# Later pick, earlier row bounds and x work one group later in a fused graph-attention and LSTM kernel

## The chip, the cores and the metric

The kernel runs on one core of a Trainium2 chip. The metric is the device time of one execution in microseconds (us). The engines have their own instruction queues, which are worked in order: TensorE (PE in the profile, PEld its weight loads), VectorE (DVE), ScalarE (ACT), GpSimd (POOL) and SyncE (SP, which here only issues transfers). They are tied together by counting semaphores.

## The reference, cut to what matters

```python
h = layernorm(x)                          # x: 8192 x 256, adj: 8192 x 8192
Wh = h @ W
e = leaky_relu(Wh @ a[:256] + (Wh @ a[256:]).T, 0.2)
e = where(adj > 0, e, -9e15)
x = x + elu(softmax(e, axis=1) @ Wh)      # graph attention

z = layernorm(x)                          # one LSTM sequence of 8192 rows, batch 1
xp = z @ W_ih.T + b_ih + b_hh
for t in range(8192):                     # the scan
    i, f, g, o = split(xp[t] + h @ W_hh.T)
    c = sigmoid(f) * c + sigmoid(i) * tanh(g)
    h = sigmoid(o) * tanh(c);  hs[t] = h
pick = argmax(hs @ W_lin.T + b_lin, -1)   # 0 or 1 for each row
w = pick * hs;  inc = cumsum(w)
out = x + 2 * hs + (inc - w) * fw_att + (inc[-1] - inc) * bw_att
```

The LSTM is computed on 128 stretches of 64 rows side by side. Each stretch first runs over the last 32 rows of the one before it to find its starting state (the warm rows), and a test at the end repeats the scan where that was not exact.

## The kernel before, in words

The 8192 rows are worked in 64 tiles of 128. Tile n holds row l of each of the 128 stretches, so that its 128 rows are also one step of the 128 side-by-side LSTM scans. The first 32 tiles are the warm rows, then one tile changes over, and then come the main tiles, in which output is also made. A last stage repeats the final 32 steps with the true states, and then the output is scaled and written.

A tile is a strip of the adjacency matrix, 128 x 8192 float32 (4 MB), in `raw[:, u]`, with two buffers by turns (u). SyncE loads it as four row sets g (`load`, L480), each in four transfers of 256 KB, as soon as the fourth transpose of the tile two before has emptied the buffer (`sp.wait_ge(turned, ...)`). For each row set ScalarE turns the adjacency into a mask (`mask`, L628) and VectorE combines it with the column term and takes the row maximum (`guard`, L740, 128 x 2048). After the four guards, `spread_tops` (L746), a small product on TensorE (`top_across`, L942) and `bounds` (six operations on 128 x 4 numbers, L751 to L763) give the row bounds that the exponentials need.

The exponentials are made by quarters c of the columns, each in two halves h: four ScalarE activations (`exponentials`, L638 and L642) and one VectorE maximum (`merge`, L770, 128 x 1024). A transpose of VectorE (`turn_blocks`, L777, 128 x 2048, two buffers `turnd`) follows each quarter, and TensorE multiplies it with `wh` in four groups of `some` (L935; a group is four matmuls, eight instructions in the profile). So a tile has 16 groups on TensorE, j = 0 to 15.

Between these, each engine's `turn(n, ...)` places the work of the tile before, m = n - 1: `divide` (L796 to L803), `elu` on ScalarE, `normalise` and `normalised` (L810 to L824), the power on GpSimd (`finish_rstd`, L539), `x_turned` (L948 on TensorE, L653 on ScalarE), `x_product` (L956), `inputs` (L660), `h_product` (L965), `gate_values`, `new_cell`, `cell_out`, `new_state` (L842), `h_turned` and `logits` (L980). In the main tiles `pick` (L848 to L852) takes the decision of the step before and adds to the running sum `S2`. GpSimd makes the output's base: `forward_part` (L564, L568), `backward_part` (L575, L577), `store_base` (L582) and `forward_weight` (L556), and stores x and the projection with `finish_x` (L534) and `finish_in` (L547).

So the order is written out by hand for every engine, and while tile n is merged in its quarters 2 and 3, tile n+1 is masked and guarded; its first two quarters are exponentiated at the end of turn n.

Of the kernel before, what the change touches and what calls it, by code (L numbers as in the profile page):

```python
# [41 lines left out]
SETS = 4  # L42
WIDE = 257
NONE_AT = -1e20
WARM = 32
# [3 lines left out]
def adj_ffn_kernel(nc, x, adj, w_gnn, a_pair, w_ih_t, w_hh_t, b_ih, b_hh, w_lin_t, b_lin, fw, bw, out):  # L49
    N = x.shape[0]  # L50
    L = N // P
# [17 lines left out]
    with ExitStack() as ctx:  # L69
# [363 lines left out]
        masked, guarded = sem("masked"), sem("guarded")  # L433
# [16 lines left out]
        TOPS = 6  # L450

        def at(n, per, k):

            return n * per + k
# [22 lines left out]
        with nc.Block() as block:  # L477
# [37 lines left out]
            @block.gpsimd  # L515
            def _(pool):

                pool.sem_inc(x1_free, 1)
                pool.sem_inc(x1_added, 1)
                pool.sem_inc(base_ready, 1)  # L520
                pool.sem_inc(gate_act, 1)
                pool.sem_inc(hT_ready, 1)
                pool.sem_inc(picked, 3)

                nc.gpsimd.memset(shift[:, :], 1.0).then_inc(shift_made, 1)
                pool.wait_ge(shift_made, 1)
                nc.gpsimd.affine_select(out=shift[:, :], in_=shift[:, :], compare_op=ALU.is_equal, fill=0.0,
                                        base=1, pattern=[[-1, P]], channel_multiplier=1).then_inc(shift_made, 1)

                def finish_x(m, position):  # L530

                    pool.wait_ge(fin, at(m, FIN, 9))
                    hold(pool)
                    pool.dma_start(x1_dram[:, bass.ds(position, 1), :].rearrange("k o d -> k (o d)"), x1[:, :]).then_inc(x1_stored, 16)  # L534

                def finish_rstd(m):

                    pool.wait_ge(fin, at(m, FIN, 12))
                    nc.gpsimd.tensor_tensor(RSTD, VE, MHALF, ALU.pow).then_inc(rstd_ready, 1)  # L539

                def finish_in(m, position):

                    pool.wait_ge(x1_stored, at(m, 16, 16))
                    pool.sem_inc(x1_free, 1)
                    pool.wait_ge(in_ready, at(m, 1, 1))
                    hold(pool)
                    pool.dma_start(xp_dram[:, bass.ds(position, 1), :].rearrange("k o g -> k (o g)"), xp[:, :]).then_inc(in_stored, 16)  # L547

                def forward_weight(n, mm, u, more):

                    pool.wait_ge(picked, at(mm, 3, 3))
                    if not (isinstance(mm, int) and mm == 0):
                        pool.wait_ge(base_ready, at(mm, 1, 1))
                    if more >= 1:
                        pool.wait_ge(bound_step, at(n, TOPS, 2 * TOPS))
                    nc.gpsimd.tensor_tensor(w3[:, :], S2[:, u, :], fb[:, 0, :], ALU.mult).then_inc(part_a, 1)  # L556

                def forward_part(mm):

                    if not (isinstance(mm, int) and mm == 0):  # L560
                        pool.wait_ge(base_stored, at(mm, 16, 0))
                    pool.wait_ge(h_ready, at(mm, 1, WARM + 1))
                    pool.wait_ge(fin, at(mm, FIN, FIN * (WARM + 1) + 7))
                    nc.gpsimd.tensor_tensor(base[:, :], x1[:, :], h2[:, :], ALU.add).then_inc(x1_added, 1)  # L564
                    pool.wait_ge(x1_added, at(mm, 1, 2))
                    hold(pool)
                    pool.wait_ge(part_a, at(mm, 3, 1))
                    nc.gpsimd.tensor_tensor(base[:, :], base[:, :], w3[:, :], ALU.add).then_inc(part_a, 1)  # L568

                def backward_part(n, mm, u, more):  # L570
                    pool.wait_ge(picked, at(mm, 3, 6))
                    pool.wait_ge(part_a, at(mm, 3, 2))
                    if more >= 1:
                        pool.wait_ge(guarded, at(n, SETS, SETS + 3))
                    nc.gpsimd.tensor_tensor(w3[:, :], S2[:, 1 - u, :], fb[:, 1, :], ALU.mult).then_inc(part_a, 1)  # L575
                    pool.wait_ge(part_a, at(mm, 3, 3))
                    nc.gpsimd.tensor_tensor(base[:, :], base[:, :], w3[:, :], ALU.subtract).then_inc(base_ready, 1)  # L577

                def store_base(mm, position):
                    pool.wait_ge(base_ready, at(mm, 1, 2))  # L580
                    hold(pool)
                    pool.dma_start(base_dram[:, bass.ds(position, 1), :].rearrange("k o d -> k (o d)"), base[:, :]).then_inc(base_stored, 16)  # L582

                def turn(n, u, more, prev, late):
                    if prev:
                        m = n - 1
                        mm = m - WARM if prev == "main" else None
                        position = m - WARM if prev == "main" else m + OFF
                        if late:
                            forward_part(mm - 1)  # L590
                        finish_rstd(m)
                        finish_x(m, position)
                        if late:
                            backward_part(n, mm - 1, u, more)
                            store_base(mm - 1, position - 1)
                        finish_in(m, position)
                        if mm is not None:
                            forward_weight(n, mm, 1 - u, more)

                for _ in tiles(pool, turn):  # L600
                    pass
                forward_part(L - 2 - WARM)
                finish_rstd(L - 1)
                finish_x(L - 1, OFF - 1)
                backward_part(L, L - 2 - WARM, 0, 0)
                store_base(L - 2 - WARM, OFF - 2)
                finish_in(L - 1, OFF - 1)
                forward_weight(L, L - 1 - WARM, 1, 0)
                pool.wait_ge(base_stored, 16 * (L - 1 - WARM))
                pool.wait_ge(h_ready, L)  # L610
                nc.gpsimd.tensor_tensor(base[:, :], x1[:, :], h2[:, :], ALU.add).then_inc(x1_added, 1)
                pool.wait_ge(x1_added, L - WARM + 1)
                hold(pool)
                pool.wait_ge(part_a, 3 * (L - 1 - WARM) + 1)
                nc.gpsimd.tensor_tensor(base[:, :], base[:, :], w3[:, :], ALU.add).then_inc(part_a, 1)
                backward_part(L, L - 1 - WARM, 1, 0)
                store_base(L - 1 - WARM, OFF - 1)
                pool.wait_ge(base_stored, 16 * OFF)
                pool.wait_ge(x1_stored, 16 * L)
                pool.wait_ge(in_stored, 16 * L)  # L620
# [111 lines left out]
            def _(dve):  # L732
# [33 lines left out]
                def merge(n, u, c, h):  # L766

                    dve.wait_ge(e_ready, at(n, 2 * QC, 2 * c + h + 1))
                    both = raw[:, u, 2 * h:2 * h + 2, c * W:(c + 1) * W]
                    v.tensor_tensor(both, ex[:, h, :, :], both, ALU.max).then_inc(merged, 1)  # L770
# [84 lines left out]
                def turn(n, u, more, prev, late):  # L855
# [9 lines left out]
                        guard(n + 1, 1 - u, 1)  # L865
                    if prev:
                        normalised(m)
                    if late:
                        pick(mm - 1, u)
                    merge(n, u, 2, 0)  # L870
                    merge(n, u, 2, 1)
                    if more >= 1:
# [4 lines left out]
                        guard(n + 1, 1 - u, 3)  # L877
                        spread_tops(n + 1, 1 - u)
                    merge(n, u, 3, 0)
                    merge(n, u, 3, 1)  # L880
                    if more >= 1:
                        bounds(n + 1, 1 - u)

                    turn_blocks(n, u, 3)
                    if more >= 1:
                        merge(n + 1, 1 - u, 0, 0)
# [42 lines left out]
            def _(pe):  # L929
# [53 lines left out]
                def turn(n, u, more, prev, late):  # L983
                    m = n - 1
                    mm = m - WARM if prev == "main" else None
                    for j in range(16):
                        some(n, u, j // 4, j % 4)
                        if prev and j == 5:
                            x_turned(m)
                        if prev and j == 6:  # L990
                            x_product(m, 0)
                            x_product(m, 1)
                        if more and j == 8:
                            top_across(n + 1)
                        if prev and j == 9:
                            if isinstance(n, int) and n == WARM + 1:
                                pe.wait_ge(shifted_h, 1)
                            h_product(m)
                        if prev and j == 14:
                            h_turned(m, mm)  # L1000
                        if prev and j == 15 and mm is not None:
                            logits(m, mm)
# [404 lines left out]
```

## Time and profile before

| what | value |
|---|---|
| median of 3 runs | 2824.76 us (2821.55 to 2826.83) |
| profiled execution, its own time | 2824.41 us |
| its span, first to last instruction | 2822.7 us |
| PE, PEld busy | 2617.1 us (93%), 1980.5 us (70%) |
| DVE busy | 2345.8 us (83%) |
| ACT busy | 2094.0 us (74%) |
| POOL busy | 430.2 us (15%) |
| HBM traffic | 131 GB/s over the span |

The busy times are means over stages that differ: a setup of some 190 us, the 64 tiles to about 2560 us, and the last stage. A change inside a tile has to be read inside a tile. What a tile costs is how long the same instruction takes to come round again.

### The profile page before, as it was taken

To read this page: it belongs to the slowest core of one execution; us is meant where nothing else is said; L and a number is where in the kernel's file an instruction comes from. 1 tells how busy PE (TensorE), PEld (TensorE's weight loads), DVE (VectorE), ACT (ScalarE), POOL (GpSimd) and SP (SyncE) were. 2 spreads that over 40 slices of the span, in tenths; PEclk is the share of its full clock that TensorE was granted. 3 is DMA by queue.
4 is the path that set the end of the run, shared out by engine and by line. 5 is a ranking of instruction groups with operands and counts; after the bars stand their busy time and mean duration, and the time that the engine had idled before them with its cause. 6 is when DMAs were issued, how large, how long until landed. Compare 5 with 4: busy or idle time off the path is not lost. (4 is left out here: it accounts for less than half of the span.)

```text
span 2822.7 us, 40400 instructions
## 1 busy us (share of the span) xinstructions
PE 2617.1 (93%) x10904; PEld 1980.5 (70%) x10904; DVE 2345.8 (83%) x3392; ACT 2094.0 (74%) x3107; POOL 430.2 (15%) x634
## 2 busy tenths in 40 slices
PE   4679999999999999999999999999999999987993
PEld 3557777777777777777777777777777777764661
DVE  4589999999999999999899999998999989853444
ACT  2578888888888888888888888888888888832331
POOL 3400000000000000000111111111111111213552
PEclk9989999999999999999999999999999999998996
DMA  9135555555555555555555555555555555512334
GB/s 264 40 75 142 141 141 141 139 134 132 133 132 133 133 134 137 141 134 141 142 144 134 129 130 129 141 136 145 145 134 129 130 129 138 138 60 77 115 122 134
DMA packets 106915, 370.58 MB, mean 131 GB/s; under 512 B 24448, under 2 KB 57728, under 8 KB 73984
## 3 DMA queue, kind: packets, MB, share of 16 engines
q1 hardware_dynamic: 91104, 320.09, 47.3%
q0 software_dynamic: 13824, 46.15, 4.2%
q10 hardware_dynamic: 1952, 3.94, 0.5%
q8 instruction: 14, 0.23, 0.0%
q14 instruction: 21, 0.17, 0.0%
HBM read 315.49 MB, written 54.59 MB: 131 GB/s over the span
## 5 line engine op out<-in xcount | busy, mean ns | idle before, releaser
L935 PE MATMUL ps_o<-wh,turnd 128*128 128x257 f32 x8192 | 1848.6, 381 | 14.8 <-DVE turnd L777 14.6
L935 PEld LDWEIGHTS ps_o<-wh,turnd 128*128 128x128 f32 x8192 | 1536.2, 190 | 287.7 <-issue 60.3
L638 ACT ACTIVATE ex<-raw,small 128x512 f32<-128x512 f32 x1024 | 677.4, 709 | 280.6 <-DVE small L763 280.4
L770 DVE TENSOR_TENSOR raw<-ex,raw 128x1024 f32<-128x1024 f32 x512 | 613.1, 1218 | 124.2 <-ACT raw L642 118.3
L642 ACT ACTIVATE raw<-raw,small 128x512 f32<-128x512 f32 x1024 | 676.2, 708 | 0.0
L740 DVE CUSTOM_DVE_ANT_0 raw<-t_sb,raw 128x2048 f32<-128x2048 f32 x256 | 583.5, 2280 | 61.0 <-ACT raw L628 54.2
L777 DVE STREAM_TRANSPOSE turnd<-raw 128x2048 f32<-128x2048 f32 x256 | 589.8, 2304 | 1.6 <-PE ps_o L935 1.6
L628 ACT ACTIVATE raw<-raw,small 128x2048 f32<-128x2048 f32 x256 | 503.7, 1992 | 72.4 <-DMA raw<-adj 59.8
L956 PE MATMUL ps_g<-wih,xnT 128*128 128x512 f32 x512 | 238.9, 610 | 31.8 <-ACT xnT L653 31.5
L965 PE MATMUL ps_g<-whh,hT 128*128 128x512 f32 x512 | 230.2, 592 | 1.2 <-ACT xp L660 1.2
L956 PEld LDWEIGHTS ps_g<-wih,xnT 128*128 128x128 f32 x512 | 93.0, 191 | 150.2 <-issue 93.2
L539 POOL TENSOR_TENSOR small<-small 128x1 f32<-128x1 f32 x64 | 44.2, 691 | 906.3 <-DVE small L819 906.3
L965 PEld LDWEIGHTS ps_g<-whh,hT 128*128 128x128 f32 x512 | 96.9, 189 | 97.5 <-issue 91.9
L564 POOL TENSOR_TENSOR base<-x,h 128x256 f32<-128x256 f32 x31 | 22.7, 732 | 522.8 <-DVE w1b L803 522.8
L547 POOL DMA_DIRECT2D xp_dram<-xp x64 | 34.4, 538 | 386.5 <-ACT xp L660 381.9
L664 ACT ACTIVATE gates<-ps_g 128x1024 f32<-128x1024 f32 x64 | 64.1, 1002 | 11.3 <-PE ps_g L965 11.3
L648 ACT ACTIVATE w<-w 128x256 f32<-128x256 f32 x64 | 26.6, 416 | 61.8 <-DVE w L801 61.8
L1143 DVE SCALAR_TENSOR_TENSOR w1b<-xp,c 128x256 f32<-128x256 f32 x32 | 13.6, 425 | 70.1 <-ACT xp L1120 70.1
L397 PE MATMUL ps_o<-turnd,raw 128*128 128x258 f32 x256 | 71.5, 404 | 0.0
L660 ACT COPY xp<-ps_g 128x1024 f32<-128x1024 f32 x64 | 63.5, 992 | 6.1 <-PE ps_g L956 6.1
L388 PE MATMUL ps_t<-ident,raw 128*128 128x128 f32 x128 | 25.8, 286 | 41.9 <-DVE raw L315 41.9
L315 DVE TENSOR_SCALAR raw<-wh,raw 128x256 f32 (+1 forms) x64 | 28.7, 451 | 37.0 <-PE ps_t L388 33.1
(172 smaller groups left out, 1800.0 us busy)
## 6 DMA issues: line engine op xcount, KB each, us to landing
raw<-adj SPq DMA_DIRECT2D x1024, 256.0 KB, 8.7
xp_dram<-xp POOLq DMA_DIRECT2D x64, 512.0 KB, 2.9
raw<-xp_dram SPq DMA_DIRECT2D x32, 512.0 KB, 3.5
wh<-x SPq DMA_DIRECT2D x32, 256.0 KB, 10.3
x_in<-x SPq DMA_DIRECT2D x64, 128.0 KB, 5.7
x_dram<-x POOLq DMA_DIRECT2D x64, 128.0 KB, 2.0
out<-wh SPq DMA_DIRECT2D x8, 1024.0 KB, 7.8
base_dram<-base POOLq DMA_DIRECT2D x32, 128.0 KB, 2.0
```

The costliest lines, as they stand in the source:

```text
L397: last = nc.tensor.matmul(ps_o[u][:, 0:WX], hnT[:, u, k, :], w_sb[:, k, :], start=k == 0, stop=k == KD - 1)
L628: nc.scalar.activation(raw[:, u, g, :], raw[:, u, g, :], ACT.Relu, bias=BIG, scale=-1e38).then_inc(masked, 1)
L638: nc.scalar.activation(ex[:, h, g % 2, :], raw[:, u, g, c * W:(c + 1) * W], ACT.Exp, bias=BOUND1[u][:, g:g + 1], scale=1.0)
L642: last = nc.scalar.activation(piece, piece, ACT.Exp, bias=BOUND2[u][:, g:g + 1], scale=SLOPE)
L660: nc.scalar.copy(xp[:, :], ps_gg[:, :]).then_inc(in_ready, 1)
L664: nc.scalar.activation(gates[:, :], ps_gg[:, :], ACT.Tanh).then_inc(gate_act, 1)
L740: v.tensor_tensor_reduce(out=piece, in0=t_sb[:, :], in1=piece, scale=1.0, scalar=NONE_AT, op0=ALU.subtract, op1=ALU.max, accum_out=gm[:, u ...
L770: v.tensor_tensor(both, ex[:, h, :, :], both, ALU.max).then_inc(merged, 1)
L777: v.transpose(turnd[:, c % 2, :].rearrange("p (b g i) -> p g b i", g=SETS, i=R), quarter(u, c).rearrange("p g (b i) -> p g b i", i=R)).the ...
L935: last = nc.tensor.matmul(ps_o[u][:, 0:D + 1], turnd[:, c % 2, b * P:(b + 1) * P], wh[:, c * BQ + b, 0:D + 1], start=c == 0 and b == 0, st ...
L956: last = nc.tensor.matmul(ps_g[h], xnT[:, k, :], wih[:, k, h * HALF:(h + 1) * HALF], start=k == 0, stop=k == KD - 1)
L965: last = nc.tensor.matmul(ps_g[h], hT[:, k, :], whh[:, k, h * HALF:(h + 1) * HALF], start=False, stop=k == KD - 1, skip_group_check=True)
```

## The change

Four edits, all of them in the order of work or in what an operation waits for. No arithmetic is added or taken away.

```diff
@@ GpSimd, forward_weight
                     if more >= 1:
-                        pool.wait_ge(bound_step, at(n, TOPS, 2 * TOPS))
+                        pool.wait_ge(cell, at(n, 3, 0))
                     nc.gpsimd.tensor_tensor(w3[:, :], S2[:, u, :], fb[:, 0, :], ALU.mult).then_inc(part_a, 1)
@@ GpSimd, backward_part
-                def backward_part(n, mm, u, more):
+                def backward_part(mm, u):
+
                     pool.wait_ge(picked, at(mm, 3, 6))
                     pool.wait_ge(part_a, at(mm, 3, 2))
-                    if more >= 1:
-                        pool.wait_ge(guarded, at(n, SETS, SETS + 3))
                     nc.gpsimd.tensor_tensor(w3[:, :], S2[:, 1 - u, :], fb[:, 1, :], ALU.mult).then_inc(part_a, 1)
@@ GpSimd, turn
                         finish_x(m, position)
+                        finish_in(m, position)
                         if late:
-                            backward_part(n, mm - 1, u, more)
+                            backward_part(mm - 1, u)
                             store_base(mm - 1, position - 1)
-                        finish_in(m, position)
@@ VectorE, turn
                     if prev:
                         normalised(m)
-                    if late:
-                        pick(mm - 1, u)
                     merge(n, u, 2, 0)
                     merge(n, u, 2, 1)
@@ VectorE, turn
                     merge(n, u, 3, 0)
-                    merge(n, u, 3, 1)
                     if more >= 1:
                         bounds(n + 1, 1 - u)
-
+                    merge(n, u, 3, 1)
+
+                    if late:
+                        pick(mm - 1, u)
                     turn_blocks(n, u, 3)
@@ TensorE, turn
                         some(n, u, j // 4, j % 4)
-                        if prev and j == 5:
+                        if prev and j == 6:
                             x_turned(m)
-                        if prev and j == 6:
+                        if prev and j == 7:
                             x_product(m, 0)
                             x_product(m, 1)
```

Three places of the built order show the moves. In the changed kernel the line numbers after L571 are one lower, so L769 there is L770 of before. First VectorE in a main tile, behind the third guard: L770 is `merge`, L751 to L763 are `bounds`, L777 is the fourth `turn_blocks`. Before:

```order
L770 TENSOR_TENSOR raw<-ex,raw 128x2x512 x2
L751 COPY small<-s_perm 128x4
L753 TENSOR_REDUCE small<-ps_t 128x4
L756 SCALAR_TENSOR_TENSOR small<-small 128x4
L759 SCALAR_TENSOR_TENSOR small<-small 128x4
L762 TENSOR_TENSOR small<-small 128x4
L763 SCALAR_TENSOR_TENSOR small<-small 128x4
L777 STREAM_TRANSPOSE turnd<-raw 128x4x16x32
```

And the same place in the changed kernel, L847 to L851 being `pick`:

```order
L769 TENSOR_TENSOR raw<-ex,raw 128x2x512
L750 COPY small<-s_perm 128x4
L752 TENSOR_REDUCE small<-ps_t 128x4
L755 SCALAR_TENSOR_TENSOR small<-small 128x4
L758 SCALAR_TENSOR_TENSOR small<-small 128x4
L761 TENSOR_TENSOR small<-small 128x4
L762 SCALAR_TENSOR_TENSOR small<-small 128x4
L769 TENSOR_TENSOR raw<-ex,raw 128x2x512
L847 TENSOR_SCALAR small<-ps_h,small 128x1
L849 TENSOR_SCALAR small<-ps_h,small 128x1
L851 SCALAR_TENSOR_TENSOR S<-h,small,S 128x256
L776 STREAM_TRANSPOSE turnd<-raw 128x4x16x32
```

One merge now stands behind the bounds, and `pick`, which stood between L824 and the merges of the third quarter, stands ahead of the fourth transpose.

Second, TensorE in a main tile, from the sixth group on (L935 a group of `some`, L948 `x_turned`, L956 `x_product`, L942 `top_across`). Before:

```order
L935 MATMUL ps_o<-wh,turnd 128x257 x8
L946 ISA
L948 MATMUL ps_x<-ident,xn 128x128 x2
L935 MATMUL ps_o<-wh,turnd 128x257 x4
L956 MATMUL ps_g<-wih,xnT 128x512 x4
L935 MATMUL ps_o<-wh,turnd 128x257 x4
L933 REGISTER_ALU
L935 MATMUL ps_o<-wh,turnd 128x257 x4
L941 REGISTER_ALU
L942 MATMUL ps_t<-spread,band 128x16
```

In the changed kernel:

```order
L934 MATMUL ps_o<-wh,turnd 128x257 x12
L945 ISA
L947 MATMUL ps_x<-ident,xn 128x128 x2
L934 MATMUL ps_o<-wh,turnd 128x257 x4
L955 MATMUL ps_g<-wih,xnT 128x512 x4
L932 REGISTER_ALU
L934 MATMUL ps_o<-wh,turnd 128x257 x4
L940 REGISTER_ALU
L941 MATMUL ps_t<-spread,band 128x16
```

The x work has gone one group of four matmuls down; what lies ahead of `top_across` is the same in sum.

Third, GpSimd in a main tile, from the store of x on, with the semaphores that each row waits for. Before:

```order
L534 DMA x_dram<-x 128x256 [waits fin]
L575 TENSOR_TENSOR w<-S,fb 128x256 [waits guarded,part_a,picked]
L577 TENSOR_TENSOR base<-base,w 128x256 [waits part_a]
L582 DMA base_dram<-base 128x256 [waits base_ready]
L547 DMA xp_dram<-xp 128x1024 [waits x1_stored,in_ready]
L556 TENSOR_TENSOR w<-S,fb 128x256 [waits bound_step,base_ready,picked]
```

In the changed kernel:

```order
L534 DMA x_dram<-x 128x256 [waits fin]
L547 DMA xp_dram<-xp 128x1024 [waits x1_stored,in_ready]
L574 TENSOR_TENSOR w<-S,fb 128x256 [waits part_a,picked]
L576 TENSOR_TENSOR base<-base,w 128x256 [waits part_a]
L581 DMA base_dram<-base 128x256 [waits base_ready]
L556 TENSOR_TENSOR w<-S,fb 128x256 [waits cell,base_ready,picked]
```

The store of the projection now goes ahead of the backward pair, which is let go by `pick` alone, and the forward multiply is let go by `new_cell`.

## Rows read from the trace of the kernel before

**Rows 1.** The page: granted TensorE clock in 40 slices, in tenths

```profile
PEclk9989999999999999999999999999999999998996
```

**Rows 2.** Who waited for whom, whole span: total us, times, longest

```profile
ACT ex L638 <- DVE small L763: 280.4, 64, 7.7
```

**Rows 3.** DVE's timeline, one main tile: start, us, instruction, idle before

```profile
1810.32 2.29 DVE L740 CUSTOM_DVE_ANT_0 raw<-t_sb,raw 128x2048 f32<-128x2048 f32 x1 [0.83 <-ACT raw L628]
...
1821.25 0.21 DVE L848 TENSOR_SCALAR small<-ps_h,small 128x1 f32<-128x1 f32 x1
...
1822.21 2.35 DVE L770 TENSOR_TENSOR raw<-ex,raw 128x1024 f32<-128x1024 f32 x2
...
1831.32 2.36 DVE L770 TENSOR_TENSOR raw<-ex,raw 128x1024 f32<-128x1024 f32 x2
1833.60 0.16 DVE L751 COPY small<-s_perm 128x4 f32 x1
...
1834.42 2.31 DVE L777 STREAM_TRANSPOSE turnd<-raw 128x2048 f32<-128x2048 f32 x1
...
1847.90 2.29 DVE L740 CUSTOM_DVE_ANT_0 raw<-t_sb,raw 128x2048 f32<-128x2048 f32 x1 [0.83 <-ACT raw L628]
```

**Rows 4.** ACT's timeline in the same main tile

```profile
1834.69 1.34 ACT L638 ACTIVATE ex<-raw,small 128x512 f32<-128x512 f32 x2 [4.91 <-DVE small L763]
...
1845.72 1.99 ACT L628 ACTIVATE raw<-raw,small 128x2048 f32<-128x2048 f32 x1
```

**Rows 5.** PE's timeline in the same main tile

```profile
1810.44 0.61 PE L980 MATMUL ps_h<-wl,hT 128*128 128x2 f32 x4
1810.97 10.70 PE L935 MATMUL ps_o<-wh,turnd 128*128 128x257 f32 x48
...
1824.04 3.70 PE L956 MATMUL ps_g<-wih,xnT 128*128 128x512 f32 x8 [0.41 <-ACT xnT L653]
...
1831.45 0.40 PE L942 MATMUL ps_t<-spread,band 128*128 128x16 f32 x2 [0.23 <-DVE spread L746]
```

**Rows 6.** PE's timeline in one warm tile

```profile
590.86 0.38 PE L974 MATMUL ps_h<-ident,h 128*128 128x128 f32 x2
591.08 12.34 PE L935 MATMUL ps_o<-wh,turnd 128*128 128x257 f32 x56
603.51 0.44 PE L948 MATMUL ps_x<-ident,xn 128*128 128x128 f32 x2
603.78 1.90 PE L935 MATMUL ps_o<-wh,turnd 128*128 128x257 f32 x8
606.25 3.70 PE L956 MATMUL ps_g<-wih,xnT 128*128 128x512 f32 x8 [0.56 <-ACT xnT L653]
...
618.66 8.86 PE L935 MATMUL ps_o<-wh,turnd 128*128 128x257 f32 x40
627.36 0.38 PE L974 MATMUL ps_h<-ident,h 128*128 128x128 f32 x2
```

**Rows 7.** SP's timeline: the fourth load issued behind the transpose of rows 3

```profile
1838.41 0.32 SPq L485 DMA_DIRECT2D raw<-adj  x1
```

**Rows 8.** Transfers, median us to landing: that fourth load, then another tile's

```profile
raw<-adj SPq DMA_DIRECT2D x1, 256.0 KB, 6.2
...
raw<-adj SPq DMA_DIRECT2D x1, 256.0 KB, 5.5
```

**Rows 9.** The page, DMA queues: packets, MB, share of 16 engines

```profile
q0 software_dynamic: 13824, 46.15, 4.2%
```

**Rows 10.** POOL's timeline in the same main tile

```profile
1826.87 0.72 POOL L575 TENSOR_TENSOR w<-S,fb 128x256 f32<-128x256 f32 x1 [6.83 <-DVE gm L740]
1827.67 0.73 POOL L577 TENSOR_TENSOR base<-base,w 128x256 f32<-128x256 f32 x1
```

**Rows 11.** DVE's groups by line in the last stage: busy us, mean ns

```profile
L1149 DVE SCALAR_TENSOR_TENSOR c<-w1b,xn 128x256 f32<-128x256 f32 x32 | 25.8, 806 | 1.1
...
L1143 DVE SCALAR_TENSOR_TENSOR w1b<-xp,c 128x256 f32<-128x256 f32 x32 | 13.6, 425 | 70.1 <-ACT xp L1120 70.1
```

More of the change, by code:

```diff
@@ L604, in _ @@
                 finish_x(L - 1, OFF - 1)
-                backward_part(L, L - 2 - WARM, 0, 0)
+                backward_part(L - 2 - WARM, 0)
                 store_base(L - 2 - WARM, OFF - 2)
@@ L615, in _ @@
                 nc.gpsimd.tensor_tensor(base[:, :], base[:, :], w3[:, :], ALU.add).then_inc(part_a, 1)
-                backward_part(L, L - 1 - WARM, 1, 0)
+                backward_part(L - 1 - WARM, 1)
                 store_base(L - 1 - WARM, OFF - 1)
```

## The prediction

> **What bounds the kernel now.** The page says that TensorE is 93% busy, and at a granted clock of full speed through the whole stretch of tiles [rows 1]. That looks like a kernel bound by TensorE, and it is nearly one, so the question is by how much not. The list of waits comes next: its largest entry inside the tiles that isn't GpSimd's is ScalarE waiting for the row bounds, 280.4 us in 64 waits [rows 2]. Then I read one main tile on each engine.
>
> VectorE starts the guard of row set 0 at 1810.32 and again at 1847.90, so a main tile costs 37.58 us [rows 3]. From that guard VectorE works without a stop of note until the bounds are done; ScalarE, which had stood still for 4.91 us, starts its exponentials at 1834.69 [rows 4]. That is 24.37 us. ScalarE then works without a stop until the mask of row set 0, which starts at 1845.72, and the guard behind it starts at 1847.90: 13.21 us. The two make 37.58, the whole period. So a ring closes with no slack in it: guard 0, the VectorE work up to the bounds, ScalarE's exponentials and mask, guard 0 of the next tile. I call it the bounds ring. TensorE follows it and loses its time in small waits: 0.41 us for `xnT` ahead of `x_product` and 0.23 us for `spread` ahead of `top_across` [rows 5]. In a warm tile the same instruction comes round after 627.36 - 590.86 = 36.50 us, with 0.56 us of idle time ahead of `x_product` [rows 6].
>
> **The change part by part.** *Pick.* It lies in the bounds ring of the main tiles, between 1821.25 and 1822.21, so it costs 0.96 us there [rows 3]. Moved behind the bounds, it leaves the ring. *Bounds between the merges.* Two merges take 1833.60 - 1831.32 = 2.28 us, one 1.14 us [rows 3]; one of them now stands behind the bounds, in all tiles. So the bounds ring falls to 37.58 - 0.96 - 1.14 = 35.48 us in a main tile and to 36.50 - 1.14 = 35.36 in a warm one. ScalarE gets its bounds about 2.1 us earlier against VectorE's fourth transpose, and its idle time of 4.91 us covers that. VectorE's short waits for the exponentials of the next tile should go too, as these now run while VectorE does the last merge, the pick and the transpose.
>
> What is late next? Two other rings.
>
> *The ring of TensorE* is its own work in a tile. The group rate stands in the warm tile: five groups from 618.66 to 627.36, 1.74 us each [rows 6]. Seven groups ahead of `x_turned` would take 12.18 us and took 603.51 - 591.08 = 12.43, so 0.25 us was lost waiting for `xn`; another 0.56 is the wait for `xnT`. Both have an extra group of cover, 1.74 us, once the x work stands one group later. The floor of a warm tile is 36.50 - 0.25 - 0.56 = 35.69 us. A main tile has `logits` on top, 1810.97 - 1810.44 = 0.53 us [rows 5], so its floor is 36.22.
>
> *The load ring.* The loads for the tile after next are let go by the fourth transpose. That ends at 1834.42 + 2.31 = 1836.73, and from guard 0 to there VectorE has 26.41 us of work [rows 3], which the change only puts in another order. The fourth transfer of row set 0 is issued at 1838.41 [rows 7] and lands 6.2 us later, so 7.9 us after the transpose; the same transfer of another tile took 5.5 [rows 8], which would make 7.2. From the start of mask 0 to guard 0 it takes 1847.90 - 1845.72 = 2.18 us [rows 3, 4]. The ring is 26.41 + 7.2 to 7.9 + 2.18 = 35.8 to 36.5 us in a main tile, and shorter by the pick, 34.8 to 35.5, in a warm one. Before, this landing was covered by about a microsecond.
>
> *GpSimd's operations.* Three of them move and none is added. Moved behind `pick`, the backward pair starts with VectorE's fourth transpose and needs 0.73 + 0.73 us plus a gap of under 0.1 [rows 10], inside a transpose of 2.31 us [rows 3]; before, it lay in the third transpose. The forward multiply, a third operation of this kind, moves from the fourth transpose to the one behind `new_cell`. So VectorE pays nothing for it, and nobody waits soon: the next reader of `base_ready` is `new_state`, most of 10 us later. The projection's store no longer queues behind the pair. But the base's store of 128 KB is now issued about as the loads start. GpSimd's queue moved 46.15 MB in 4.2% of the span, 118.6 us [rows 9], so 128 KB takes about 0.34 us of the transfer engines: between nothing and 0.34 us more for the landing of row set 0. If that cover of the transposes is gone, the price is in rows of the last stage, where GpSimd's operations do run beside VectorE's: L1149 takes 806 ns there, and L1143, of the same form, 425 [rows 11], so 0.38 us for each meeting. The Trainium skill, page "SBUF — State Buffer", section "Who interferes with whom", says that a VectorE instruction with two inputs in SBUF and a GpSimd instruction that reads SBUF block each other for a whole instruction, and one with a single input doesn't; the trace agrees in kind, and by that rule too the sum is unchanged while the three stay beside transposes.
>
> *x one group later.* Beside the waits above, it leaves two groups, 3.5 us, between `x_product` and `h_product` for ScalarE's copy of the projection, where there were three. The copy follows the exponentials of the fourth quarter, which end about when `x_product` does; I cost it at nothing. `top_across` stands where it stood, and the spread is ready 0.96 us earlier in a main tile, which covers its 0.23.
>
> **The sum.** In a warm tile TensorE's 35.69 is the longest ring, so it costs 35.7: 0.80 us gained. In a main tile TensorE's 36.22 and the load ring's 35.8 to 36.85 (store and all) lie on each other, and where landings scatter by 0.7 us the longer one sets each tile; I take 36.45, near the middle of the upper half, so 1.13 gained. There are 31 warm periods and 30 main ones: 0.80 x 31 + 1.13 x 30 = 24.8 + 33.9 = 59 us. The profiled execution took 2824.4 us, the median is 2824.8; both less 59 is about 2765 to 2766. I say 2765.
>
> **The rivals.** *The load ring is the bound* at its upper end, 36.85 in main tiles, with the base's store in the way. For it: the store falls exactly there. Against it: it has nearly landed when the first load's data flow. Gain 0.73 x 30 + 24.8 = 47, so 2778 us.
>
> *TensorE was the bound all along* and only the recorded waits go: (0.41 + 0.23) x 30 + 0.56 x 31 = 37, so 2788 us. Against it: the bounds ring closes to the hundredth.
>
> *GpSimd and VectorE block each other: slower.* If GpSimd's three moved operations miss the transposes and meet merges, each can put its whole length and a semaphore's delay into VectorE's part of the rings, some 0.85 us each, 2.6 a tile. It decides from 2.0 us a tile on, where it has eaten the 59 us; at 2.6 it ends 78 - 59 = 19 us above, at 2844 us. By the 0.38 us of the measured meetings it would only cost 34 and end at 2799. Against it: the release is the end of the very operation behind which the transpose starts, with 0.7 us to spare.
>
> *Nothing happens* because some wait I did not see holds the period: 2825.
>
> **How the numbers follow.** The forecast (2755 to 2774) has 0.70, the load ring 0.13, TensorE's own waits 0.07, the port 0.04, nothing 0.02, and below 2755 lies 0.04: TensorE at its floor in every tile would give 0.81 x 31 + 1.36 x 30 = 66 us, 2759, and I see little under that. The range is 2754 to 2786: the forecast, the load ring and its scatter. A measurement of this kernel can tell about 0.2%, 5.6 us, from no change; faster by more has 0.94, within it 0.02, slower 0.04.
>
> **What the changed profile would show.** Right: a main period of 36.3 to 36.6 us and a warm one of 35.6 to 35.8; ScalarE's idle time ahead of the exponentials behind the bounds down from 4.9 to 2 to 3 us; no wait for `xnT` on TensorE; VectorE's waits for L642 gone and its wait ahead of guard 0 longer, and mask 0 waiting for its load in main tiles; transposes still at 2.3 us and merges at 1.2. Wrong: merges or GpSimd operations well above their old durations, TensorE waiting at L965 or L942, or row set 0 landing more than 8.3 us after the fourth transpose.

## The result and the profile after

The changed kernel takes 2754.47 us in the median of 4 runs (2752.66 to 2756.24), against 2825.11 us (4 runs) before: a ratio of 0.975, 95% interval 0.9735 to 0.9766, so 70.6 us faster. Timed a second time, beside the last experiments, it took 2760.12 us, 0.9776 (0.9763 to 0.979). The forecast was 2765 us. So the direction was right and the gain larger than said: 59 us forecast, 65 to 71 measured in the two timings.

The period of a tile tells most of it. A line's first and last start in a stretch, over its count less one, gives it. Of the changed kernel, L795 (the first operation of `divide`, once a tile) in the warm tiles and in the main tiles; the columns are count, ns (least, median, most), first and last start:

```profile
L795 DVE TENSOR_SCALAR small<-ps_o x29: 151/154/155, 300.0 to 1292.1; 128x1 f32<-128x1 f32 x29
...
L795 DVE TENSOR_SCALAR small<-ps_o x25: 151/154/155, 1509.5 to 2383.9; 128x1 f32<-128x1 f32 x25
```

A warm tile costs (1292.1 - 300.0) / 28 = 35.43 us, a main tile (2383.9 - 1509.5) / 24 = 36.43. The same line in the kernel before:

```profile
L796 DVE TENSOR_SCALAR small<-ps_o x28: 151/153/155, 302.7 to 1288.5; 128x1 f32<-128x1 f32 x28
...
L796 DVE TENSOR_SCALAR small<-ps_o x24: 152/154/155, 1512.0 to 2376.1; 128x1 f32<-128x1 f32 x24
```

That is 36.51 and 37.57. Over 31 warm and 30 main periods the change is 1.08 x 31 + 1.14 x 30 = 68 us, which lies between the two timings.

VectorE in one main tile of the changed kernel (answers to [rows 3]):

```profile
1798.46 2.29 DVE L739 CUSTOM_DVE_ANT_0 raw<-t_sb,raw 128x2048 f32<-128x2048 f32 x1 [1.86 <-ACT raw L627]
...
1818.48 1.23 DVE L769 TENSOR_TENSOR raw<-ex,raw 128x1024 f32<-128x1024 f32 x1
1819.63 0.16 DVE L750 COPY small<-s_perm 128x4 f32 x1
...
1820.44 1.22 DVE L769 TENSOR_TENSOR raw<-ex,raw 128x1024 f32<-128x1024 f32 x1
1821.58 0.21 DVE L847 TENSOR_SCALAR small<-ps_h,small 128x1 f32<-128x1 f32 x1
...
1822.54 2.31 DVE L776 STREAM_TRANSPOSE turnd<-raw 128x2048 f32<-128x2048 f32 x1
1824.77 2.32 DVE L769 TENSOR_TENSOR raw<-ex,raw 128x1024 f32<-128x1024 f32 x2
...
1834.88 2.29 DVE L739 CUSTOM_DVE_ANT_0 raw<-t_sb,raw 128x2048 f32<-128x2048 f32 x1 [1.78 <-ACT raw L627]
```

And ScalarE in it (answers to [rows 4]):

```profile
1820.72 1.34 ACT L637 ACTIVATE ex<-raw,small 128x512 f32<-128x512 f32 x2 [2.64 <-DVE small L762]
...
1832.69 2.00 ACT L627 ACTIVATE raw<-raw,small 128x2048 f32<-128x2048 f32 x1 [0.84 <-DMA raw<-adj]
```

Three things are to be seen. ScalarE's idle time ahead of the exponentials fell from 4.91 to 2.64 us. The two merges behind the fourth transpose, which had waited 0.56 and 1.23 us for the exponentials, no longer wait. And mask 0 now waits 0.84 us for its transfer; in these stretches of the kernel before it waited for it in no tile. The load ring can be added up: guard 0 to the end of the fourth transpose, 1824.85 - 1798.46 = 26.39 us; to the landing, which is the start of mask 0, 1832.69 - 1824.85 = 7.84; to the next guard 0, 2.19. Together 36.42, and the next guard 0 does start 36.42 us behind the first. The ring that held the kernel before, through the bounds, has 0.84 us of slack. So main tiles are held by the load ring.

TensorE in one warm tile (answers to [rows 6]):

```profile
1005.27 0.38 PE L973 MATMUL ps_h<-ident,h 128*128 128x128 f32 x2
1005.48 14.08 PE L934 MATMUL ps_o<-wh,turnd 128*128 128x257 f32 x64
1019.40 0.38 PE L947 MATMUL ps_x<-ident,xn 128*128 128x128 f32 x2
1019.62 1.91 PE L934 MATMUL ps_o<-wh,turnd 128*128 128x257 f32 x8
1021.36 3.60 PE L955 MATMUL ps_g<-wih,xnT 128*128 128x512 f32 x8
1024.79 1.90 PE L934 MATMUL ps_o<-wh,turnd 128*128 128x257 f32 x8
...
1040.64 0.38 PE L973 MATMUL ps_h<-ident,h 128*128 128x128 f32 x2
```

No wait is shown. The period is 1040.64 - 1005.27 = 35.37 us, so TensorE's own work is not more than that. The ring through the bounds has closed here too. VectorE in the same tile, guard 0 and the next guard 0:

```profile
1006.37 2.29 DVE L739 CUSTOM_DVE_ANT_0 raw<-t_sb,raw 128x2048 f32<-128x2048 f32 x1 [0.82 <-ACT raw L627]
...
1041.76 2.29 DVE L739 CUSTOM_DVE_ANT_0 raw<-t_sb,raw 128x2048 f32<-128x2048 f32 x1 [0.83 <-ACT raw L627]
```

ScalarE in it, the first exponentials behind the bounds and mask 0:

```profile
1028.54 1.34 ACT L637 ACTIVATE ex<-raw,small 128x512 f32<-128x512 f32 x2 [2.46 <-DVE small L762]
...
1039.58 1.99 ACT L627 ACTIVATE raw<-raw,small 128x2048 f32<-128x2048 f32 x1
```

That is 22.17 us, then 11.04, then 2.18, together 35.39, and mask 0 does not wait. In 3 of the 28 warm tiles of the stretch mask 0 does wait for its transfer, 0.06 to 0.19 us, and these take 35.55 to 35.69 us. So in warm tiles TensorE's ring and the bounds ring lie within 0.02 us of each other, with the load ring just behind, and this trace can't say which of the first two holds them.

The busy time by stretch: the length of the stretch, then busy time and count of TensorE, of its weight loads, of VectorE, ScalarE and GpSimd, then the granted clock, the share of the transfer engines and GB/s. First 1000 us of warm tiles, then 900 us of main tiles:

```profile
300.00:1300.00 1000.00, 999.94 (x4238) 784.14 (x4237) 934.12 (x1248) 871.95 (x1216) 48.01 (x86) 1.00 0.57 141
1500.00:2400.00 900.00, 897.03 (x3811) 696.21 (x3811) 834.45 (x1159) 763.37 (x1064) 150.26 (x221) 1.00 0.57 141
```

TensorE is busy 999.94 of 1000 us in the warm tiles, at a granted clock of 1.00.

GpSimd in the same main tile (answers to [rows 10]):

```profile
1818.81 0.54 POOL L547 DMA_DIRECT2D xp_dram<-xp  x1 [10.66 <-ACT xp L659]
1822.79 0.72 POOL L574 TENSOR_TENSOR w<-S,fb 128x256 f32<-128x256 f32 x1 [3.44 <-DVE S L851]
1823.59 0.73 POOL L576 TENSOR_TENSOR base<-base,w 128x256 f32<-128x256 f32 x1
1824.98 0.60 POOL L581 DMA_DIRECT2D base_dram<-base  x1 [0.66 <-POOL base L576]
1828.31 0.72 POOL L556 TENSOR_TENSOR w<-S,fb 128x256 f32<-128x256 f32 x1 [2.72 <-DVE c L833]
```

The pair lies inside the transpose of 1822.54 to 1824.85, the forward multiply inside the one behind `new_cell`, and all keep their 0.72 to 0.73 us. The base's store is issued 0.13 us behind the transpose, where the loads begin.

### The profile page after: what moved, and what is told of

It is laid out like the page before. It is cut to its first block and busy times, and to the rows that moved or that the text cites. A ratio compares the mean times of both kernels' runs of the same rounds, so it can differ in the third digit from the quotient of the medians.

```text
span 2753.4 us, 40400 instructions
## 1 busy us (share of the span) xinstructions
PE 2589.6 (94%) x10904; PEld 1989.2 (72%) x10904; DVE 2337.6 (85%) x3392; ACT 2094.9 (76%) x3107; POOL 428.5 (16%) x634
## 5 line engine op out<-in xcount | busy, mean ns | idle before, releaser
L641 ACT ACTIVATE raw<-raw,small 128x512 f32<-128x512 f32 x1024 | 676.2, 708 | 0.0
L769 DVE TENSOR_TENSOR raw<-ex,raw 128x1024 f32<-128x1024 f32 x512 | 612.4, 1211 | 33.1 <-ACT raw L641 30.0
L1119 ACT ACTIVATE xp<-ps_g 128x512 f32<-128x512 f32 (+1 forms) x32 | 15.7, 491 | 51.4 <-PE ps_g L1086 51.4
```

The lines of the kernel that those rows point to most:

```text
L641: last = nc.scalar.activation(piece, piece, ACT.Exp, bias=BOUND2[u][:, g:g + 1], scale=SLOPE)
```

## The experiments

All ratios are to the kernel before, run on the same chip. Periods are read as above. Each part was first made alone.

**The pick alone.**

```diff
                         normalised(m)
-                    if late:
-                        pick(mm - 1, u)
@@
                         bounds(n + 1, 1 - u)
+                    if late:
+                        pick(mm - 1, u)
                     turn_blocks(n, u, 3)
```

> The kernel before with the pick alone moved, from behind the normalisation to ahead of the fourth transpose (behind the bounds); all else as before. Bounds-ring theory: the pick's 0.96 us leave the ring of 37.58 us in the main tiles only, so the main period falls to 36.6 us, the warm one stays at 36.5, and the whole falls by about 29 us, to 2796. TensorE theory (TensorE's own waits were the bound): the spread comes 0.96 us earlier, its wait of 0.23 us goes, 7 us gained, 2818.

2819.08 us, 0.9982 (0.9973 to 0.9992). The numbers of the bounds-ring theory for the main tiles and the whole did not come: the main period is 37.34 us, not 36.6. The TensorE theory's 2818 did, but two later experiments, the bounds alone and the pick with the store ahead, refute what it stands for. GpSimd's timeline of this kernel, round a fourth transpose that ends at 1838.01, shows what was forgotten:

```profile
1836.05 0.72 POOL L575 TENSOR_TENSOR w<-S,fb 128x256 f32<-128x256 f32 x1 [14.73 <-DVE S L852]
...
1838.32 0.59 POOL L582 DMA_DIRECT2D base_dram<-base  x1 [0.73 <-POOL base L577]
1839.17 0.54 POOL L547 DMA_DIRECT2D xp_dram<-xp  x1 [0.27 <-issue]
```

ScalarE's mask 0 in the same kernel, one tile earlier:

```profile
1809.42 2.00 ACT L628 ACTIVATE raw<-raw,small 128x2048 f32<-128x2048 f32 x1 [0.71 <-DMA raw<-adj]
```

GpSimd's queue is worked in order. With the pick late, the backward pair waits for it, and the projection's store, 512 KB that had been ready for long, waits behind the pair. Both stores then go out into the first microseconds of the loads, and mask 0 waits for its transfer. This was a theory made after the fact; two of the later experiments test it.

**The bounds alone.**

```diff
-                    merge(n, u, 3, 1)
                     if more >= 1:
                         bounds(n + 1, 1 - u)
+                    merge(n, u, 3, 1)
```

> The kernel before with the row bounds alone moved, to between the two merges of the fourth quarter. Bounds-ring theory: one merge, 1.14 us, leaves the ring in all tiles; main period near 36.45, warm period 35.4 to 35.7 (there TensorE's own work is next), so about 2758 to 2768. TensorE theory: no change, as x stands where it stood and the spread comes no earlier, 2825.

2761.56 us, 0.9775 (0.9758 to 0.9791). Main period 36.50, warm 35.54 us. The line of the main tiles:

```profile
L796 DVE TENSOR_SCALAR small<-ps_o x25: 151/154/155, 1514.1 to 2390.0; 128x1 f32<-128x1 f32 x25
```

TensorE as the first bound is refuted, and this one edit makes 63 of the 71 us. With the pick still in it, the bounds ring is 37.58 - 1.14 = 36.44 us, and the load ring of the changed kernel is 36.42: that is why the pick, on top of this, has next to nothing to give. The changed kernel with x back, below, is this kernel with the pick and GpSimd's edits added, and its main period is 36.55.

**x later alone.**

```diff
-                        if prev and j == 5:
+                        if prev and j == 6:
                             x_turned(m)
-                        if prev and j == 6:
+                        if prev and j == 7:
```

> The kernel before with x turned and multiplied one group later on TensorE, nothing else. Bounds-ring theory: TensorE's recorded wait for xnT (0.41 to 0.56 us a tile) goes and turns into another wait of TensorE, the periods stay at 37.58 and 36.50, 2825. TensorE theory: the waits are gained, 0.41 x 30 + 0.56 x 31 = 30 us, 2795.

2823.51 us, 0.9995 (0.9986 to 1.0005): nothing, as the ring says. TensorE's rows show where the wait went:

```profile
1827.16 3.60 PE L956 MATMUL ps_g<-wih,xnT 128*128 128x512 f32 x8
1831.05 2.01 PE L935 MATMUL ps_o<-wh,turnd 128*128 128x257 f32 x8 [0.30 <-DVE turnd L777]
1833.45 0.39 PE L942 MATMUL ps_t<-spread,band 128*128 128x16 f32 x2 [0.39 <-DVE spread L746]
```

No wait for `xnT` any more; TensorE comes sooner to the third transpose and to the spread, and waits there.

**GpSimd's pair right behind the early pick.**

```diff
                     pool.wait_ge(part_a, at(mm, 3, 2))
-                    if more >= 1:
-                        pool.wait_ge(guarded, at(n, SETS, SETS + 3))
```

> The kernel before without GpSimd's wait for the third guard ahead of the backward pair, so that the pair (0.72 and 0.73 us) starts at the end of the early pick and runs beside the two merges of the third quarter instead of beside a transpose; no result depends on that wait. Port theory (the engines hold each other up where VectorE has two inputs in SBUF): the merges, 1.14 us each, grow by 0.4 to 0.7 each, in the bounds ring of the main tiles, so the main period grows by 0.8 to 1.4 us and the whole by 24 to 42 us, 2849 to 2867. Rival (the hold-up does not reach merges): nothing moves, 2825.

2853.81 us, 1.0103 (1.0086 to 1.012); main period 38.63 us, 1.06 more. VectorE's timeline in a main tile, the end of the pick, the two merges and the guard behind them:

```profile
1832.91 0.48 DVE L850 SCALAR_TENSOR_TENSOR S<-h,small,S 128x256 f32<-128x256 f32 x1
1833.31 2.88 DVE L768 TENSOR_TENSOR raw<-ex,raw 128x1024 f32<-128x1024 f32 x2
1836.11 2.81 DVE L738 CUSTOM_DVE_ANT_0 raw<-t_sb,raw 128x2048 f32<-128x2048 f32 x1
```

The second of the two merges by itself:

```profile
1834.44 1.75 DVE L768 TENSOR_TENSOR raw<-ex,raw 128x1024 f32<-128x1024 f32 x1
```

GpSimd's timeline there, the pair:

```profile
1833.56 1.55 POOL L573 TENSOR_TENSOR w<-S,fb 128x256 f32<-128x256 f32 x1 [2.43 <-DVE S L850]
1835.19 1.59 POOL L575 TENSOR_TENSOR base<-base,w 128x256 f32<-128x256 f32 x1
```

GpSimd's operations double, 0.72 to 1.55 us, the merges grow from 2.35 to 2.88 for the two, and the guard behind them from 2.28 to 2.81. The rows look like a taking of turns: the first merge keeps its 1.13 us from start to start, GpSimd's operation, begun 0.25 us into it, ends 0.67 us into the second merge, and it is the second merge that grows; the same then happens with GpSimd's second operation and the guard. So each of the two costs VectorE about 0.53 us, together the 1.06 of the period. Where GpSimd's operations start is worth 29 us here.

**The changed kernel with x back.** The third edit undone.

> The changed kernel with x turned and multiplied at the sixth and seventh group again, as before. Load-ring theory (main tiles are held by the load ring at 36.43 us, warm ones by TensorE's own 35.38 us of work): the main period stays, within 0.1; the warm one rises to the 35.54 us of the kernel with the bounds alone moved, because TensorE waits for xnT again; 31 x 0.15 = 5 us, 2759. Rival (the x move is worth its recorded waits in every tile, 0.4 to 0.6 us): 24 to 36 us slower, 2779 to 2791.

2766.04 us, 0.9792 (0.9776 to 0.9808). Warm period 35.59, main 36.55 us. Slower than the changed kernel's two timings by 12 and by 6 us, where 5 were said. The warm tiles lose 0.13 to 0.16 us against the changed kernel's two profiles (35.43 and 35.46); the main tiles lose 0.12 against the first (36.43) and 0.03 against the second (36.52), which is not clear of the difference between the two. Nothing like the recorded waits of the kernel before. Here VectorE does wait for TensorE in the warm tiles, and in those of the changed kernel no engine is shown to; the numbers are the total, the times and the longest of these waits in 300 to 1300 us:

```profile
DVE turnd L776 <- PE ps_o L934: 8.8, 28, 0.3
```

So with x early TensorE's ring takes part in holding the warm tiles, and the x edit takes it down to where the bounds ring stands.

**The changed kernel with the forward multiply let go by the bounds.** The wait for `cell` is the wait for `bound_step` again.

> The changed kernel with the forward multiply of GpSimd let go by the bounds again, so that it runs right behind the backward pair and its store, beside the two merges behind the fourth transpose. Load-ring theory: those merges grow by some 0.3 us, inside VectorE's idle 1.8 us ahead of guard 0, so the time stays, 2754. Rival (each meeting on the shared ports costs its length): 0.3 to 0.7 us x 30, 9 to 21 us slower.

2759.89 us, 0.9772 (0.9756 to 0.9788). The intervals of this and the changed kernel overlap, and its second timing is the same within 0.2 us; the main period of 36.53 us is also that of the changed kernel's second profile, 36.52. The two merges behind the fourth transpose do grow, from 2.32 to 2.85 us in the tile at 1832.67, by more than the 0.3 that was said, but inside VectorE's idle time ahead of guard 0. Hidden, as far as this measurement goes.

**The changed kernel with the pick behind the fourth transpose.**

```diff
                 def backward_part(mm, u, n=None):
                     pool.wait_ge(picked, at(mm, 3, 6))
+                    if n is not None:
+                        pool.wait_ge(cell, at(n, 3, 0))
@@
-                    if late:
-                        pick(mm - 1, u)
                     turn_blocks(n, u, 3)
+                    if late:
+                        pick(mm - 1, u)
```

> The changed kernel with the pick moved once more, from ahead of the fourth transpose to behind it, and GpSimd's backward pair waiting for the new cell as well (it then runs beside the transpose behind it). Load-ring theory: the pick's 0.96 us leave the load ring of the main tiles, 36.43 to 35.47 us; next is TensorE's own work, 35.38 + 0.53 for the logits = 35.91, so the main period is 35.9 to 36.0 and the whole falls by 0.45 x 30 = 14 us, to 2740. TensorE theory (main tiles are already at TensorE's work): unchanged, 2754.

2748.34 us, 0.9727 (0.9711 to 0.9743); main period 36.05 us, where 2740 us and 35.9 to 36.0 were said. The load ring let go of the main tiles: mask 0 waits for its transfer in 4 of 24, by 0.12 us at most, and not in this one:

```profile
1832.20 2.01 ACT L629 ACTIVATE raw<-raw,small 128x2048 f32<-128x2048 f32 x1
```

**The changed kernel with the projection's store behind the pair**, as before; the `finish_in` edit undone.

> The changed kernel with the projection's store (512 KB) on GpSimd's queue behind the backward pair and the base's store again, as before. Load-ring theory: both stores are then issued as the loads of the tile after next start, row set 0 lands about 8.8 us behind the fourth transpose instead of 7.8, as in the kernel with the pick alone moved, and the main period rises by 1.0 us to 37.4; the whole to about 2784. Rival (stores and loads do not slow each other): unchanged, 2754.

2788.2 us, 0.9875 (0.9858 to 0.9891); main period 37.33 us, 0.9 more:

```profile
L795 DVE TENSOR_SCALAR small<-ps_o x24: 153/155/155, 1519.0 to 2377.5; 128x1 f32<-128x1 f32 x24
```

The transfers of its main tiles, 1500 to 2400 us, median us from issue to landing in the last column:

```profile
xp_dram<-xp POOLq DMA_DIRECT2D x24, 512.0 KB, 8.9
base_dram<-base POOLq DMA_DIRECT2D x24, 128.0 KB, 5.0
```

And of the changed kernel:

```profile
xp_dram<-xp POOLq DMA_DIRECT2D x24, 512.0 KB, 2.9
...
base_dram<-base POOLq DMA_DIRECT2D x24, 128.0 KB, 4.4
```

The store that lands in 2.9 us when it is issued 6 us ahead of the fourth transpose takes 8.9 among the loads, and the loads pay for it: row set 0 lands 8.7 us behind the fourth transpose in the median of these tiles, against 7.8 in the changed kernel.

**The pick alone, with the store ahead.** The first experiment, and `finish_in` ahead of `backward_part`.

> The kernel before with the pick moved as in the first experiment, and GpSimd's store of the projection put ahead of the backward pair as in the changed kernel; the bounds, x and GpSimd's two waits stay as before. Load-ring theory: the first experiment gained only 0.18 us a main tile because both stores were issued into the start of the loads; with the 512 KB gone ahead, row set 0 lands 7.7 to 7.8 us behind the fourth transpose again, the bounds ring of 37.58 - 0.96 = 36.62 us holds the main tiles, and the whole comes to about 2796. Rival (the pick is worth no more than it showed): 2819.

2794.93 us, 0.99 (0.9885 to 0.9915), main period 36.61 us:

```profile
L796 DVE TENSOR_SCALAR small<-ps_o x25: 150/153/155, 1506.5 to 2385.1; 128x1 f32<-128x1 f32 x25
```

It is 30 us faster than the kernel before, the 29 us that were said for the first experiment, of which that one had shown 5. Together with the kernel whose store was put back, this settles the cause.

**The changed kernel and the one with the pick behind the transpose, side by side.**

> The changed kernel as it is, to stand on the same chip beside the next one. Both theories: 0.975 of the kernel before.

> The kernel with the pick behind the fourth transpose and the backward pair behind the new cell once more, in more rounds. By the periods of its trace (36.04 against 36.43 us in the mean of the main tiles) it is 0.39 x 30 = 12 us faster than the changed kernel, 0.971 of the kernel before; by its first timing only 6 us, 0.973.

The changed kernel: 2760.12 us, 0.9776 (0.9763 to 0.979). The one with the pick behind the transpose: 2746.06 us, 0.9726 (0.9712 to 0.9739). The intervals lie apart, 14 us between the medians. It is the fastest version found. In its main stretch TensorE, again the first of the engines, is busy 898.87 of 900 us:

```profile
1500.00:2400.00 900.00, 898.87 (x3855) 705.02 (x3854) 867.89 (x1178) 772.91 (x1077) 158.92 (x225) 1.00 0.56 143
```

Its main period is 35.98 us, and 35.37 for a warm tile with 0.53 for the logits makes 35.90, an estimate. The rings through the bounds (35.48) and through the loads (36.42 - 0.96 = 35.46) are shorter, so what is left in its main tiles is nearly all TensorE's own work.

## Why the prediction was right, and where it missed

**The bound.** Right. The ring through the bounds closed at 37.58 us, and the experiments with the bounds alone and x alone bear it out: taking 1.14 us out of the ring gave 1.07 a main tile and 0.97 a warm one, taking TensorE's waits away gave none.

**The bounds ring after the change** was put at 35.48 us in a main tile. It is no longer the bound there, with 0.84 us of wait for the transfer on ScalarE's side of it, which agrees with the load ring's 36.42 less 35.48 to within 0.1.

**The main tiles.** Forecast 36.45, measured 36.43 and 36.52, and for the reason given: the load ring, 7.8 us of landing where 7.2 to 7.9 was said, the base's store among it. That the number is met to 0.02 us is luck: it was picked in a span of 35.8 to 36.85 because TensorE's 36.22 lay in it, and that term stood 0.2 us or more too high. The cover of the transposes held too: 2.31 us as ever, with GpSimd's pair inside. Beside merges, which have two inputs in SBUF, both engines pay, GpSimd's operation with 1.55 us for 0.72 and two merges with 2.88 for 2.35. That is the rule of the Trainium skill, page "SBUF — State Buffer", section "Who interferes with whom", as to which operations meet; the sizes are the measured ones.

**The warm tiles** are the term that was mis-sized. I put them at 35.7 us, with TensorE's work at 35.69, and TensorE's work is at most 35.37. The step that failed is "the floor of a warm tile is 36.50 - 0.25 - 0.56". It took the recorded idle time, 0.56 us, for the whole loss. The group behind `x_product` in the tile of [rows 6]:

```profile
609.79 3.64 PE L935 MATMUL ps_o<-wh,turnd 128*128 128x257 f32 x16
```

From the group ahead of `x_product` to its start it was 606.25 - 603.78 = 2.47 us in [rows 6] and is 1.74 now, so 0.73 went; and `x_product` itself, to the start of the next group, takes 1024.79 - 1021.36 = 3.43 us, where it took 609.79 - 606.25 = 3.54. With the 0.25, and 0.05 more behind `x_turned` (0.27 to 0.22 us), that makes 1.14 us, against 36.50 - 35.37 = 1.13. The warm period itself fell by 1.08, where 0.80 was said, over 31 tiles 9 us: the difference between the 59 us of the forecast and the 68 of the periods. With TensorE's term right, the bounds ring, put at 35.36, would have stood beside it as the longest: it closes at 35.39. By the same mistake TensorE's floor in a main tile was put at 36.22; a kernel whose main period is 35.98 shows that it is not above that. This had no effect but on the choice above, as the load ring lies above both.

**The pick.** Its 0.96 us did leave the bounds ring, and bought nothing on top of the bounds, since the load ring, in which it stayed, stood at the same length. The sum came out right because it took the longest ring, not the sum of the parts.

**GpSimd's queue.** "The projection's store no longer queues behind the pair" stood in the prediction as a remark with no price. It has one, about 0.9 us a main tile and 28 to 34 us in all (the experiment with the store behind the pair). I named the 128 KB that would come among the loads and missed the 512 KB that the edit keeps away from them. So the forecast for the main tiles holds by an edit that it gave no price.

**The rivals.** That TensorE was the bound all along is refuted. The load ring was the bound of the main tiles, but in the middle of its range. The rival on the slower side had the mechanism right and the price too high: two badly placed operations cost 1.06 us a tile together, 0.53 each and not 0.85.

**The signs.** The main period, ScalarE's idle time (2.64 us), the missing wait for `xnT`, mask 0's wait and the lengths of transposes and merges came as said. The warm period did not, and in warm tiles VectorE still waits once for L641, 0.65 us. Of the signs of being wrong one came in small: in the 24 main tiles the weight load of `top_across` (L941) waits 9.8 us in all for the spread (15.2 before), without a cost to the period, which the load ring sets.

What stays open: which of the two rings holds the warm tiles. Also, the base's store seems to cost the loads 0.1 to 0.3 us (the fourth load lands 7.8 and 7.9 us behind the transpose in the medians of the changed kernel's two profiles, and 7.7 and 7.6 in those of the kernel with the pick behind the transpose, where the store goes later), but it was not moved alone. And the changed kernel's two timings differ by 0.2%, so that differences of 5 us between single experiments are not to be leaned on.

## What to carry to other kernels

Write down every ring of waits that comes round with the period, with its sum, and not only the one that closes: the gain of an edit ends at the second longest, here 1.14 us into a promise of 2.1. An engine whose queue also issues transfers has two kinds of lateness; when its compute work is made to wait, look at which transfer stands behind it and what that will then meet. And count the loss around a wait as the distance between starts against a tile without the wait, not as the idle time that the profile records.

## What the runs showed of the hardware

A TensorE wait cost more than its recorded idle time here: 0.73 us between starts for a recorded 0.56 [rows 6], and the eight matmul instructions behind it took 3.54 us against 3.43. A store of 512 KB, issued about 1 us behind the release of 4 MB of loads, delayed the first megabyte of them by about 0.9 us, and took 8.9 us itself instead of 2.9. A GpSimd operation of 0.72 us that began inside a merge took 1.55 us, and the merge after it 1.75 instead of 1.22; beside a transpose neither cost the other anything (0.72 and 2.31 us).
